# Four buffers and new stage orders for the second norm of a decoder layer, weight loads last in SyncE's round

## What was changed

The x tiles of the second norm get four buffers in place of two (the buffers of the first norm, which is over by then), and its normed rows get two in place of one. On SyncE `s_load` is split: x is loaded two rounds ahead, y too, in a stage of its own; the store of the normed rows comes a round later; in each round of the tail and of C's first ten the new order is rows for stage C, B's transfers, the second norm's, the sums of the shared expert, and the weight loads last. ScalarE, VectorE, TensorE and GpSimd get new stage orders in the first stage, its tail and C's first ten rounds; `s_evac` moves one round later; GpSimd starts the first norm a round earlier. The ten rounds are written out in place of a loop. At the start the load of wdown waits until wgate has landed.

```diff
-        hS = s9h.take(D, F32)
-        xS = [s9h.take(D, F32) for _ in range(2)]
+        hS = [s9h.take(D, F32) for _ in range(2)]
+        xS = [*xin, *xcen]
...
+            for k in range(KD):
+                sp.wait_ge(wg_in[k], 16)
             sp.dma_start(wd32, wdown[:]).then_inc(wd_in, 16)
...
+            def s_load(s):
+                if s.t < 4:
+                    sp.wait_ge(x_cen, T)
+                    sp.wait_ge(x_q, covered(s.t + T - 1) if s.t >= 2 else T - 2)
+                else:
+                    sp.wait_ge(s_x2out[s.t % 4], 16 * (s.t // 4))
+                    sp.wait_ge(s_h, s.t - 3)
+                sp.wait_ge(x1_out[s.u], 16 * (s.h + 1))
+                sp.dma_start(xS[s.t % 4], tiles(x1_d, s.t)).then_inc(s_x[s.t % 4], 16)
+
+            def s_load_y(s):
+                before(sp, s_x2, s.t, 2)
+                last_tile = min(s.t + E_B - 1, J_B - 1)
+                sp.wait_ge(b_out[last_tile % 2], 16 * (last_tile // 2 + 1))
+                sp.dma_start(yS[s.u], tiles(yB_d, s.t)).then_inc(s_y[s.u], 16)
...
-            stages = [(3, store_x1), (4, b_load, all_b), (B_LAG + 1, b_store, all_b),
-                      (load_ctx_pair[0] - 2, *load_ctx_pair[1:]), (3, store_hb)]
+            b_stages = [(4, b_load, all_b), (B_LAG + 2, b_store, all_b)]
+            s_stages = [(T + 5, s_stored), (T - 2, s_load), (T + 2, s_storeh), (T, s_storex2), (T - 2, s_load_y)]
+            w_stage = (W_FROM - 1, load_w, (0, W_ONES))
+            stages = [*b_stages, (3, store_x1), (load_ctx_pair[0] - 2, *load_ctx_pair[1:]), (3, store_hb), *s_stages, w_stage]
...
-            s_stages = shifted([(2, s_stored), (0, s_storex2), (1, s_storeh), (-1, s_load)], -S_LAG)
-            c_stages = [(-2, c_rows_in, shared_first), (1, c_store), (0, c_sum_in, shared_first)]
...
-            pipeline(sp, TILES, [w_loads[0], *s_stages, *c_stages], begin=2, end=W_TWOS - 1)
-            pipeline(sp, TILES, [*w_loads, *s_stages, *c_stages], begin=W_TWOS - 1, end=S_ROUNDS)
+            c_stages = [(1, c_store), (0, c_sum_in, shared_first)]
+            pipeline(sp, TILES, [(-2, c_rows_in, shared_first), *late, *c_stages, *w_loads], begin=-2, end=S_ROUNDS, loop=False)
...
-            stages = [(3, residual1), (B_LAG + 1, b_rest, all_b), (0, lambda s: swiglu(s, 0)), (3, spread1), (3, moments1),
+            stages = [(3, residual1), (B_LAG + 1, b_rest, all_b), (0, lambda s: swiglu(s, 0)), (3, spread1), (-1, x_int), (3, moments1),
...
-            drain = [(T + 1, norm2), *stages, (T, residual2), (T, spread2), (T, moments2), (T + 1, s_rest), (T + 3, keep_logits),
-                     (W_FROM, split_lo, (0, W_ONES))]
+            drain = [(B_LAG + 1, b_rest, all_b), (3, residual1), (3, spread1), (1, g_absmax), (T, residual2), (3, moments1),
+                     (T + 1, norm2), (T, spread2), (1, g_reciprocal), (1, g_factor), (T, moments2), (B_LAG, b_prod, all_b),
+                     (3, norm1), (1, d_int), (T + 1, s_rest), (T + 3, keep_logits), (W_FROM, split_lo, (0, W_ONES))]
...
-            drain = [*stages, (T + 3, s_router), (T + 2, s_turn)]
+            drain = [(B_LAG, b_first, all_b), (2, d_turn), (B_LAG + 1, b_second, all_b), (2, down), (B_LAG, b_turn_a, all_b),
+                     (T + 3, s_router), (T + 2, s_turn)]
```

More of the change, by code:

```diff
@@ L367, in build @@
         b_hi, b_lo, b_y, b_yev, b_out = sem("b_hi"), sem("b_lo"), sem("b_y"), sem("b_yev"), two("b_out")
-        s_x, s_y = two("s_x"), two("s_y")
+        s_x, s_y = [sem(f"s_x1in{i}") for i in range(4)], two("s_y")
         s_x2, s_st, s_mo, s_rs, s_small = sem("s_x2"), sem("s_st"), sem("s_mo"), sem("s_rs"), sem("s_small")
-        s_h, s_hi, s_lo, s_x2out, s_hout = sem("s_h"), sem("s_hi"), sem("s_lo"), two("s_x2out"), two("s_hout")
+        s_h, s_hi, s_lo, s_x2out, s_hout = sem("s_h"), sem("s_hi"), sem("s_lo"), [sem(f"s_x2out{i}") for i in range(4)], two("s_hout")
         s_T, s_ev, s_lg, s_lgev = sem("s_T"), sem("s_ev"), sem("s_lg"), sem("s_lgev")
@@ L405, in slot_9_free, with slot_6_free @@
                 engine.wait_ge(s_hout[u], 16 * HALF)
-                engine.wait_ge(s_x2out[u], 16 * HALF)
+        def slot_6_free(engine):
+            engine.wait_ge(s_h, T)
+            for n in range(4):
+                engine.wait_ge(s_x2out[n], 16 * (T // 4))
         def out_tiles(flat, n):
@@ L432, in build @@
         assert W_ONES % 2 == 0 and W_LAST % 2 == 0
+        W_SLOT_6 = (6 * LOADS_PER_SLOT - W_ONES) // 2
+        assert W_SLOT_6 == W_TWOS - 1 and W_SLOT_6 + S_LAG < 0
         def straight(begin, end, stages):
@@ L493, in b_store, with s_storex2, s_storeh, s_stored @@
                 sp.dma_start(yB_d[bass.ds(at, P), :], yrow[s.u][:]).then_inc(b_out[s.u], 16)
+            def s_load(s):
[12 more added lines that the diff above has]
+                sp.dma_start(yS[s.u], tiles(yB_d, s.t)).then_inc(s_y[s.u], 16)
+            def s_storex2(s):
+                sp.wait_ge(s_x2, s.t + 1)
+                sp.dma_start(tiles(x2_d, s.t), xS[s.t % 4]).then_inc(s_x2out[s.t % 4], 16)
+            def s_storeh(s):
+                sp.wait_ge(s_hi, s.t + 1)
+                sp.wait_ge(s_lo, s.t + 1)
+                sp.dma_start(tiles(hC_d, s.t), rowsS[s.u]).then_inc(s_hout[s.u], 16)
+            def s_stored(s):
+                sp.wait_ge(s_hout[s.u], (s.h + 1) * 16)
+                sp.wait_ge(s_x2out[s.t % 4], (s.t // 4 + 1) * 16)
             def load_w(s):
@@ L500, in load_w @@
                 sp.dma_start(wstage[s.u][:], wmoe[bass.ds(s.t * P, P), :]).then_inc(w_in[s.u], 16)
[L503 to L527, removed]
+            all_b = (0, J_B)
             load_ctx_pair = ctx_chunks(load_ctx)
-            stages = [(3, store_x1), (4, b_load, all_b), (B_LAG + 1, b_store, all_b),
-                      (load_ctx_pair[0] - 2, *load_ctx_pair[1:]), (3, store_hb)]
+            b_stages = [(4, b_load, all_b), (B_LAG + 2, b_store, all_b)]
+            s_stages = [(T + 5, s_stored), (T - 2, s_load), (T + 2, s_storeh), (T, s_storex2), (T - 2, s_load_y)]
+            w_stage = (W_FROM - 1, load_w, (0, W_ONES))
+            stages = [*b_stages, (3, store_x1), (load_ctx_pair[0] - 2, *load_ctx_pair[1:]), (3, store_hb), *s_stages, w_stage]
             straight(-3, -1, stages)
@@ L533, in _ @@
             sp.dma_start(gd, gdown.broadcast_to([P, IA])).then_inc(gd_in, 16)
-            straight(-1, T - 1, stages)
-            straight(T - 1, C0 - 2, [*stages, (W_FROM - 1, load_w, w_first), (T + 2, s_stored), (T, s_storex2), (T + 1, s_storeh), (T - 1, s_load)])
+            straight(-1, T + 3, stages)
+            straight(T + 3, C0 - 2, [*b_stages, *s_stages, w_stage])
             def c_rows_in(s):
@@ L575, in _ @@
             shared_first, shared_last = (0, R0), (R1, TILES)
+            late = shifted([*b_stages, *s_stages, w_stage], C0)
             twos, ones = w_twos(load_w), w_ones(load_w)
             w_loads = [(twos[0] - 1, *twos[1:]), (ones[0] - 1, *ones[1:])]
-            s_stages = shifted([(2, s_stored), (0, s_storex2), (1, s_storeh), (-1, s_load)], -S_LAG)
-            c_stages = [(-2, c_rows_in, shared_first), (1, c_store), (0, c_sum_in, shared_first)]
[L580 to L585, removed]
-            pipeline(sp, TILES, [w_loads[0], *s_stages, *c_stages], begin=2, end=W_TWOS - 1)
-            pipeline(sp, TILES, [*w_loads, *s_stages, *c_stages], begin=W_TWOS - 1, end=S_ROUNDS)
-            pipeline(sp, TILES, [w_loads[1], *c_stages], begin=S_ROUNDS, end=R0, kind=(0, R0))
+            c_stages = [(1, c_store), (0, c_sum_in, shared_first)]
+            pipeline(sp, TILES, [(-2, c_rows_in, shared_first), *late, *c_stages, *w_loads], begin=-2, end=S_ROUNDS, loop=False)
+            pipeline(sp, TILES, [(-2, c_rows_in, shared_first), *c_stages, w_loads[1]], begin=S_ROUNDS, end=R0, kind=(0, R0))
             pipeline(sp, TILES, [(1, c_store)], begin=R0, end=R1 - 2, kind=(R0, R1))
@@ L710, in s_rstd @@
                 rsqrt_chain(s_small, s.t, mv2[s.u][:, 1:2], EPS_LN, var2[:], rstd2[s.u][:], s_rs)
-            straight(-4, C0, [(-4, gather_x), (-2, small_x), (3, small_b), (1, small_g), (0, lambda s: gains(s, 0)),
-                              (2, gather_res), (3, h_lo), (0, lambda s: gains(s, 1)), (T, s_rstd)])
-            pipeline(pool, T, [(S_LAG, s_rstd)], begin=0)
+            straight(-5, C0 - 1, [(1, lambda s: gains(s, 1)), (3, small_b), (1, small_g), (0, lambda s: gains(s, 0)), (2, gather_res),
+                                  (-5, gather_x), (-3, small_x), (3, h_lo), (T, s_rstd)])
+            pipeline(pool, TILES, [(S_LAG, s_rstd, whole)], begin=-1, end=S_ROUNDS, loop=False)
             def gather(s, order, done, index, inv, dst, table, t0=0):
@@ L853, in s_split @@
                 before(act, s_T, s.t, 2)
-                act.copy(rowsS[s.u][:, 0:D], hS).then_inc(s_hi, 1)
+                act.copy(rowsS[s.u][:, 0:D], hS[s.u]).then_inc(s_hi, 1)
             def s_evac(s):
@@ L861, in _ @@
             all_b = (0, J_B)
```

(54 more changed lines are left out.)

## The program it belongs to

```python
x = x + bitlinear_swiglu(_layernorm(x), w_gate, g_gate, w_down, g_down)   # ternary weights, 8-bit rows, 1408 wide
x = x + xattn(_layernorm(x), tok, ctx)        # one of 4 experts by token id: silu(x W) * (x W) W, 512 wide
x = x + ffn(_layernorm(x), gate_w, w_gate, w_up, w_down, sw_gate, sw_up, sw_down)

# _layernorm(x): (x - mean) / sqrt(var + 1e-5)
# ffn: logits = x @ gate_w.T; the top 2 of 8 experts, 352 wide, weighted by softmax,
#      plus a shared expert: silu(x @ sw_gate) * (x @ sw_up) @ sw_down, 704 wide
```

## Where the time went without the edit

| | |
|---|---|
| median of 3 runs | 966.87 us (966.47 to 967.3) |
| profiled execution, its own time | 967.47 us |
| its span | 965.7 us, mean granted clock 0.913 |
| PE busy | 736.1 us (76%) |
| DVE busy | 470.7 us (49%) |
| ACT busy | 396.9 us (41%) |
| POOL busy | 274.1 us (28%) |
| moved by DMA | 128.32 MB, mean 133 GB/s |

### Profiler output for the unedited kernel

How to read it: one execution, slowest core, us unless ns; L and a number is a source line. 1 busy time by engine, 2 the same in 40 slices (tenths; PEclk the granted TensorE clock), 3 DMA queues, 4 the chain that set the end, 5 groups by cost and what they waited for, 6 DMA issues and landing times.

```text
span 965.7 us, 16660 instructions
## 1 busy us (share of the span) xinstructions
PE 736.1 (76%) x4848; PEld 439.2 (45%) x4865; DVE 470.7 (49%) x848; ACT 396.9 (41%) x570; POOL 274.1 (28%) x380
## 2 busy tenths in 40 slices
PE   0056579999998675465246989999999999999970
PEld 0023335555554342333134545666666666666640
DVE  4767777787766644443343476432222222222570
ACT  5556566666765334233133334432332233222210
POOL 1343655666654111000000000111111111110775
PEclk9987879999999998777577899999999999999995
DMA  9223323333336876525544334422222222221963
GB/s 360 76 85 103 122 71 111 99 99 121 94 100 191 250 205 200 179 90 165 170 127 151 128 124 147 146 77 88 76 76 87 87 76 76 87 87 66 364 207 148
DMA packets 68135, 128.32 MB, mean 133 GB/s; under 512 B 26417, under 2 KB 26417, under 8 KB 67441
## 3 DMA queue, kind: packets, MB, share of 16 engines
q1 hardware_dynamic: 58560, 96.45, 30.1%
q0 software_dynamic: 9520, 31.20, 10.4%
HBM read 83.06 MB, written 39.58 MB: 127 GB/s over the span
## 4 chain that ended last, share of the span: by engine, by line
PE 55%; DVE 12%; issue 12%; DMA 7%; POOL 6%; ACT 5%; SPq 1%; POOLq 1%; DVEq 0%; ACTq 0%
PE banks L1458 40%; PE banks L1443 4%; PE banks L1423 3%; PE banks L1450 3%; DMA rows<-hC_d 3%; PE banks L1550 2%; DMA w_lo<-yB_d 2%; DVE w_lo L1197 2%; ACT w_hi L847 2%; POOL out_x L752 1%; POOL w_hi L697 1%; DMA w_hi<-in_x,invT 1%; DVE w_lo L1141 1%; DVE w_hi L1149 1%; POOL smA L646 1%
## 5 line engine op out<-in xcount | busy, mean ns | idle before, releaser
L1458 PE MATMUL banks<-w_hi,hT 128*128 (+1 forms) x1288 | 316.9, 323 | 9.6 <-DVE w_lo L1197 3.5
L1458 PE MATMUL banks<-w_lo,hT 128*128 (+1 forms) x644 | 207.6, 322 | 0.0
L1458 PEld LDWEIGHTS banks<-w_hi,hT 128*128 128x128 f16 x1288 | 126.6, 98 | 86.0 <-issue 14.7
L1458 PE MATMUL banks<-w_hi,cpT 128*128 (+1 forms) x426 | 144.8, 395 | 1.3 <-DVE cpT L1288 1.3
L900 ACT ACTIVATE cs<-banks 128x352 f32<-128x352 f32 x71 | 32.9, 463 | 183.3 <-PE banks L1458 183.2
L1288 DVE TENSOR_TENSOR cpT<-banks,cpT 128x384 f16<-128x384 f32 x71 | 39.5, 557 | 133.6 <-ACT cpT L905 133.5
L1284 DVE TENSOR_TENSOR cs<-banks,cs 128x352 f32<-128x352 f32 x71 | 37.1, 523 | 129.6 <-ACT cs L900 129.5
L1423 PE MATMUL banks<-w_hi,w_lo 128*128 128x352 bf16 x384 | 81.3, 325 | 20.3 <-DVE w_lo L1265 10.8
L718 POOL COPY idx<-invC 128x1 int32 (+1 forms) x39 | 7.2, 184 | 288.0 <-PE banks L1450 287.9
L1450 PE MATMUL banks<-eyeH,rows 128*128 128x128 f16 x440 | 35.6, 227 | 69.1 <-DMA rows<-hC_d 69.1
L1458 PE MATMUL banks<-w_lo,cpT 128*128 (+1 forms) x213 | 84.3, 396 | 0.0
(11 more groups left out here) (218 smaller groups left out, 1208.5 us busy)
## 6 DMA issues: line engine op xcount, KB each, us to landing
wstage<-in_wmoe SPq DMA_DIRECT2D x40, 544.0 KB, 4.5
yC_d<-yrow SPq DMA_DIRECT2D x39, 256.0 KB, 2.0
w_hi<-x_d SPq DMA_DIRECT2D x20, 256.0 KB, 5.2
yB_d<-yrow SPq DMA_DIRECT2D x19, 256.0 KB, 2.6
hB_d<-rows SPq DMA_DIRECT2D x17, 256.0 KB, 2.1
w_hi<-in_wgate SPq DMA_DIRECT2D x3, 1408.0 KB, 10.0
wstage<-in_ctxt SPq DMA_DIRECT2D x8, 512.0 KB, 4.7
x_d<-w_lo SPq DMA_DIRECT2D x16, 256.0 KB
```

The lines of the kernel that those rows point to most:

```text
L1458: mm = pe.matmul(to, a(k, pa), w(k, pw), start=(begins and k == 0 and n == 0), stop=(ends and k == steps - 1 and n == 2))
```

## Expected

Late loads of yB and rows bound the shared expert's rounds, then the weight-buffer circle would; 967 - 45 (ten rounds) - 5 (tail) + 1 (new orders) = 918 us, 892 to 946 in 8 of 10 cases.

## Measured

Faster: a run takes 9.2% less time than it did.

The changed kernel takes 876.36 us (median of 10 runs, 871.13 to 881.62), the kernel before beside it 966.67 us (962.77 to 970.25). The ratio is 0.9077 with a 95% interval of 0.9048 to 0.9106: faster by 9.2%, about 90 us. The profiled execution took 876.75 us for a span of 875.0 us.

A forecast was written before the change was run, and what follows sets the result against it.

The forecast's parts named there:

- What bounds the stretch: 388 to 538 us: TensorE and DMA engines not full; late loads of yB and rows make a round take 16.7 us.
- four x buffers and loads two rounds ahead, before the weights: Shared expert beside second norm: takes both load waits off the chain; ten rounds save about 4.5 us each, 45 us.
- The circle of the weight buffers: Same ten rounds: largest remaining limit; two weight loads with issue 7 us, second split about 1.1 and 1.3 us.
- 9.5 us, and 10.5 with the waits for the store of x3: Length of a round set by the weight buffers, without and with SyncE's remaining waits for that store.
- The stage before it has nothing to give: First stage, before the 345 to 400 us tail: TensorE busy 158.19 of 170 us, so no gain.
- 1 us lost to new orders: Stage before the tail: new orders can cost a few us; the sum adds 1 us.
- The later wdown load moves little: Later load of wdown: little effect, no size given.
- The tail, "about 5 us": Tail of the first stage, 345 to 400 us, TensorE busy 35.05 of 55: new orders give about 5 us.
- The other side, "TensorE waits 3 us a round": First stage's sixteen rounds: new orders cost 48 us; with weight circle at least 14 us, about 1005 us; slower 0.04.

## Looking back

### Why the prediction was right in its direction and too small by nearly half

**What caused the result.** The kernel became 90.3 us faster (966.67 to 876.36), where 49 us were forecast. The main cause is the place of the weight loads in SyncE's list during the first ten rounds of the shared expert. Before, they stood first: SyncE waited at them until VectorE had freed the buffers at the end of its round, and everything behind them was issued late and landed behind 1.1 MB. With that one move made in the kernel before, it took 916.4 us in place of 966.5, and the ten rounds 91.8 us in place of 148.4; with the loads put first again in the changed kernel (and the load of the rows behind the second norm's transfers, as before) it took 929.5 us. What this held up for TensorE was the load of the rows for the shared expert: TensorE waited 69.1 us for it in the ten rounds before, 14.8 us with the one move, and not at all in the changed kernel. The second cause is the place of `x_int`: with that step put back alone the changed kernel took 900.7 us. Of the 41 us that the forecast fell short, some 18 lie in the first stage, 17 in the ten rounds, 12 in the tail and 4 at the start, less 9 that later rounds gave back.

**What bounds the stretch: right.** The forecast read that neither TensorE nor the DMA engines were full and that the late loads of yB and of the rows made a circle of 16.7 us a round. The kernel before with the weight loads last confirms it: the same work took 91.8 us in place of 148.4. The Trainium skill ("DMA: Bandwidth & Descriptors", section "Queues, rings and completion order") says that the transfers SyncE issues share one queue on the DMA engines and that each engine takes up their descriptors in order; the trace agrees: in the changed kernel one store of the shared sums (256 KB) took 2.10 us when nothing had been issued for 4 us, and another 6.69 us when seven transfers, two weight loads among them (2.4 MB in all), had been issued in the 6 us before it.

**The credit for "four x buffers and loads two rounds ahead, before the weights": half wrong.** Order and lookahead were taken as one. With one round of lookahead the ten rounds took 83.2 us, with two 86.6; with two rounds and the old order 137.6. Of these two only the order counts. Four buffers don't help without it (137.6 against 148.4), and the kernel before reached 91.8 us with two; they weren't taken out of the changed kernel by themselves.

**The circle of the weight buffers, "9.5 us, and 10.5 with the waits for the store of x3": mis-sized.** Ten rounds took 86.6 us, 8.7 each, and the saving was 61.8 us where 45 were forecast. The forecast had put both loads and their issues (7 us) and a split behind them (2.4 us) into one circle. But there are two buffers, and each is loaded again when its own chunk is split: by my estimate one circle is a landing (5.0 us, the median of the run), a split of 1.11 us on ScalarE and one of 1.29 us on VectorE, which sum to 7.4 us. The rest, 1.3 us a round, is about the wait for the store of the shared sums, behind which the weight loads are issued: 2.0 to 6.7 us in every other round, 13.4 us in all. This circle reaches TensorE by a way that the forecast didn't have: `s_evac`, ScalarE's copy for the router, stands behind the splits in ScalarE's list, and TensorE waited 15.6 of its 16.0 idle us for it. No run moved `s_evac` ahead of the splits. The clock was missed as well: the granted clock rose from 0.72 to 0.96 over these rounds, and TensorE's busy time in them fell from 78.9 to 70.6 us.

**"The stage before it has nothing to give" (and 1 us lost to new orders): wrong, and the step that failed most.** The stage gained 20.8 us up to its last `x_evac`, 3.6 of them before the first and 17.2 between the two. The forecast was read off a window from 130 to 300 us, in which TensorE was busy for 158 of 170. The stage starts at 45 us, and the slices from 48 to 145 us in the page before stood at 5, 6, 5 and 7 tenths. From 74 to 157 us TensorE was busy for 57.85 of 83 us at a clock of 0.82, and waited 24.4 us for `x_int`. The changed kernel waits 0.6 us for it from 74 to 142 us, and its first nine tiles arrive 16.5 us earlier. The run with `x_int` put back shows the size, 24.4 us at the end of the stage; it is even more than the whole gain. With `x_int` late and all else new, the way from the first `x_evac` to the last took 235.1 us, where the kernel before took 227.9 and the changed one 210.8, so the other new places in this stage gain nothing in sum without it; what they are worth beside it was not tried. The list of GpSimd, with its old order put back, changed nothing (875.9 us).

**"The later wdown load moves little": 3.6 us, likely.** The first x tile reached VectorE at 20.69 us where it was 26.88, probably since 2.8 MB of wdown no longer shared the DMA engines with its gather, and the first `x_evac` came 3.6 us earlier. All runs with the later load had it at 40.2 to 41.3 us, GpSimd's old list among them, both without at 44.9. It wasn't taken out alone, so this is argued from traces.

**The tail, "about 5 us": 17.5 us.** In the kernel before, a round of it ran through three engines in turn (chain of waits; L847 is ScalarE's split of a weight chunk, L1229 `norm2`, L1206 `b_rest`):

```profile
363.28 1.12 ACT w_hi L847
...
365.64 0.54 DVE w_hi L1229
366.18 0.61 DVE w_lo L1206
366.79 0.94 issue
367.73 2.76 PE banks L1458 x12
```

In the changed kernel the two products of the expert stand together and TensorE goes from round to round by itself:

```profile
322.45 5.35 PE banks L1473 x24
327.80 0.44 PE banks L1495 x4
...
328.52 0.47 PE banks L1465 x8
...
329.20 5.35 PE banks L1473 x24
```

These rounds are 6.75 us in place of 9.3 to 11. In the lists two things moved: VectorE's `norm2` no longer stands ahead of `b_rest`, which TensorE needs; and ScalarE's split no longer stands behind an `s_evac` of the same round, which waits for TensorE's own transposes, since `s_evac` comes a round later and early in the list. The kernel before with the weights last in the ten rounds kept a slow tail (124.2 us against 120.4), and all five variants of the changed kernel a fast one (102.9 to 107.2), so it is the new lists or buffers of the tail; which of them was not tried.

**What wasn't foreseen: 9.3 us given back.** From the 11th round on the weight load stands behind the store of the shared sums, and SyncE has to wait for VectorE's sums before it can issue that store: 72.2 us in all in this stretch, 37.1 in the kernel before. With the load put first there the stretch took 91.8 us against 99.2, and that wait 37.5 us.

**The other side, "TensorE waits 3 us a round" in the first stage: it did not come,** but it named the right place; waits of 5 to 6 us a round for `x_int` were there, in the kernel before.

### What to carry to other kernels

In an in-order queue, put last in each round the transfer whose wait ends last, however urgent it seems (here 56.6 us of ten rounds by one move); what matters is when the things behind it can be issued, and more buffers don't cure an order. Look at a stage from its start: an average over its settled part hid a start full of waits at a low clock, where 17 us were to be had. In an engine's list, a step that the bottleneck waits for goes ahead of steps that wait for a third engine; and a list that helps in one stretch (weights last) should be checked again in the next, where another wait ends last.

### What the hardware showed

**The clock makes a short wait dear.** In the kernel before, the ten matmuls of `down` in four early rounds came behind a wait of some 5 to 6 us, and took nearly twice as long as later (chain of waits; first a round behind a wait of 6.30 us, then one behind 0.94 us):

```profile
106.53 4.47 PE banks L1443 x10
...
157.83 2.32 PE banks L1443 x10
```

In the changed kernel one gap of 5.2 us in the tail shows the same (busy time by stretch, the clock is the number after POOL's):

```profile
304.00:308.80 4.80, 4.79 (x41) 2.75 (x39) 2.15 (x6) 1.21 (x2) 1.55 (x4) 1.00 0.91 282
308.80:314.00 5.20, 0.00 (x0) 0.00 (x0) 1.23 (x3) 1.73 (x3) 0.00 (x0) 0.67 1.07 263
314.00:317.00 3.00, 2.91 (x7) 1.10 (x8) 2.97 (x5) 1.26 (x2) 0.00 (x0) 0.50 1.06 419
317.00:341.00 24.00, 23.32 (x162) 12.53 (x161) 16.71 (x30) 14.71 (x21) 4.21 (x8) 0.99 1.08 329
```

After the idle stretch TensorE ran at a granted clock of 0.50 and then at full again. The Trainium skill ("TensorE: Matmul & The Clock Gate", "Part 1: The HAM clock gate") gives two levels, 1.2 GHz when idle and 2.4 GHz when busy; 4.47 against 2.32 us for the same ten matmuls agrees. So the 24 us that `x_int` cost are waits and the low clock behind them together; the runs don't part the two (from 74 to 157 us the granted clock was 0.77 with `x_int` late and 0.93 in the changed kernel).

**The DMA engines were full for 24 us without stopping TensorE.** From 317 to 341 us in the changed kernel they had a busy share of 1.08 at 329 GB/s, while TensorE was busy for 23.3 of 24 us. Just before, from 308.8 to 314 us, they were as full (1.07), and TensorE stood still: it waited 5.3 us for the load `hT<-hB_d`, which had been issued only at 307.4 us and took 5.74 us. So full engines by themselves don't stop TensorE; a load issued late behind them does.
